# Row sums of the adjacency on TensorE in four column groups, up to five pieces ahead of the products

**Trace summary.** How to read it: one execution, slowest core, us unless ns; L and a number is a source line. 1 busy time by engine, 2 the same in 40 slices (tenths; PEclk the granted TensorE clock), 3 DMA queues, 4 the chain that set the end, 5 groups by cost and what they waited for, 6 DMA issues and landing times.

```text
span 1895.8 us, 20518 instructions
## 1 busy us (share of the span) xinstructions
PE 1575.9 (83%) x7008; PEld 1206.5 (64%) x7008; DVE 1532.6 (81%) x1415; ACT 972.5 (51%) x710; POOL 249.7 (13%) x226
## 2 busy tenths in 40 slices
PE   0455759979898886977786999999999999999997
PEld 0344646757676664755675888887765565677775
DVE  7889887749999998777877877689965777879887
ACT  0323425624444445644443776578746666556662
POOL 0000000000000001888872000000000000000110
PEclk9878979989898887988998999999999999999999
DMA  9945637730000003967956997999956678588982
GB/s 390 395 178 232 255 120 285 273 143 1 11 20 13 11 11 128 405 248 278 368 185 258 359 357 272 352 365 340 337 195 240 227 268 298 190 312 314 358 343 113
DMA packets 72533, 447.86 MB, mean 236 GB/s; under 512 B 9633, under 2 KB 14625, under 8 KB 21793
## 3 DMA queue, kind: packets, MB, share of 16 engines
q1 hardware_dynamic: 57024, 415.26, 57.9%
q10 hardware_dynamic: 11360, 23.53, 3.4%
q0 software_dynamic: 4096, 8.40, 1.3%
HBM read 436.67 MB, written 10.49 MB: 236 GB/s over the span
## 4 chain that ended last, share of the span: by engine, by line
PE 34%; DVE 27%; issue 15%; POOL 11%; ACT 4%; DMA 1%; DVEq 0%; ACTq 0%; POOLq 0%
PE ps L1136 16%; POOL gathered L387 9%; PE ps L1144 8%; DVE top_v L1027 7%; DVE top_i L1029 4%; DVE low L711 4%; PE ps L1100 4%; DVE a_sum L694 3%; DVE low L703 2%; ACT high L424 2%; PE ps L1160 2%; PE ps L1165 1%; DVE t L730 1%; ACT high L433 1%; PE ps L1070 1%
## 5 line engine op out<-in xcount | busy, mean ns | idle before, releaser
L711 DVE TENSOR_TENSOR low<-raw,high 128x2048 fp32r<-128x2048 f32 x304 | 691.5, 2311 | 174.0 <-ACT high L424 115.0
L424 ACT ACTIVATE high<-raw 128x2048 fp32r<-128x2048 f32 x304 | 570.1, 1908 | 112.5 <-PE ps L1144 97.9
L1136 PE MATMUL ps<-high,xh 128*128 128x512 f32 x1280 | 410.5, 402 | 15.8 <-ACT high L424 12.6
L1136 PE MATMUL ps<-high,xl 128*128 128x512 f32 x1280 | 399.9, 394 | 0.0
L1144 PE MATMUL ps<-low,xh 128*128 128x512 f32 x1280 | 351.9, 397 | 53.2 <-DVE low L711 53.0
L1144 PEld LDWEIGHTS ps<-low,xh 128*128 128x128 f32 x1280 | 239.8, 190 | 120.8 <-DVE low L711 69.0
L1136 PEld LDWEIGHTS ps<-high,xh 128*128 128x128 f32 x1280 | 236.6, 190 | 109.0 <-issue 51.3
L1136 PEld LDWEIGHTS ps<-high,xl 128*128 128x128 f32 x1280 | 243.1, 190 | 52.7
L387 POOL DMA_INDIRECT gathered<-scaled_rows,ids x128 | 189.9, 1483 | 51.2 <-issue 38.8
L633 ACT ACTIVATE scores<-ps 128x1024 f32<-128x1024 f32 x128 | 122.2, 1027 | 125.9 <-DVE top_i L1029 93.7
L703 DVE TENSOR_TENSOR low<-raw,high 128x2048 fp32r<-128x2048 f32 x64 | 144.8, 2289 | 44.4 <-ACT high L433 42.1
(11 more groups left out here) (179 smaller groups left out, 1310.2 us busy)
## 6 DMA issues: line engine op xcount, KB each, us to landing
raw<-at SPq DMA_DIRECT2D x396, 1024.0 KB, 5.5
xr<-x_in ACTq DMA_DIRECT2D x12, 512.0 KB
x_after<-t ACTq DMA_DIRECT2D x12, 512.0 KB, 6.8
xr<-x_after ACTq DMA_DIRECT2D x12, 512.0 KB
scaled_rows<-t ACTq DMA_DIRECT2D x4, 512.0 KB, 3.2
gathered<-scaled_rows,ids POOLq DMA_INDIRECT x128, 5.9
out<-t ACTq DMA_DIRECT2D x4, 512.0 KB, 4.4
w_sb<-w ACTq DMA_DIRECT2D x6, 64.0 KB, 9.4
```

The lines of the kernel that those rows point to most:

```text
L424: act.activation(high[:, q % HI], raw[:, slot_of(s, q)], ACT.Copy).then_inc(hi_ready, 1)
L711: TT(low[:, slot], raw[:, slot], high[:, q % HI].bitcast(F32), ALU.subtract).then_inc(lo_ready, 1)
L1136: mm(acc(p, i * BANK, BANK), x_part[:, at_tile + j, :], chunk(high[:, q % HI, j], i), start=(q, j) == (0, 0) and x_part is xh[b], stop=False)
```

**Old kernel.**

| | before |
| --- | --- |
| time, median of 3 runs | 1898.94 us |
| the profiled execution's own time | 1897.56 us |
| span of the profiled execution | 1895.8 us |
| VectorE busy | 1532.6 us (81%) |
| TensorE matmul busy | 1575.9 us (83%) |
| ScalarE busy | 972.5 us (51%) |
| DMA, mean over the span | 236 GB/s |

**Reference program.**

```python
def _lap_mul(A, x):
    d = 1.0 / jnp.sqrt(jnp.sum(A, axis=-1))
    return d[:, None] * (A @ (d[:, None] * x))

z = _lap_mul(A, x) @ W1 + b1                 # first layer: x has 4096 x 128 elements
z = jax.nn.leaky_relu(z, negative_slope=0.1)
...                                          # four nearest rows of z for each row
out = _lap_mul(S + A, x) @ W2 + b2           # S: those neighbours alone
...                                          # layers 2 to 4: products with A again
adj_norm = d_inv_sqrt[:, None] * (adj + I) * d_inv_sqrt[None, :]   # row sums again, layer 4
```

**Patch.**

`add_piece` of VectorE and the tile `a_sum` go. For each piece TensorE gets four matmuls (`sum_piece`) with 32 columns of ones, each into its own 32 rows of one PSUM bank, accumulated over the 16 pieces of a panel. They are issued up to `LEAD` = 5 pieces ahead of the products. ScalarE evicts the bank (`sum_rows`) in its queue behind the 13th piece of the panel (t = 13 of 0 to 15), and 8 small matmuls with `pick_sums` turn it into the columns of sums. The steps of `finish(SUMS, ...)` move in the queues of VectorE and ScalarE from the panel's end to the same place, the sums' columns lie in another bank (`SPARE`), and the broadcast of the row sums is done in two halves through that bank (steps 4 and 5). The core of the diff:

```diff
-LATE_ENDS[0] = [(SUMS, 3, 4)]
+LATE_ENDS[0] = [(SUMS, 3, 4), (SUMS, 3, 5)]
...
+LEAD = 5
...
-        a_sum = at_byte("a_sum", [2, JT, PW], F32, xh1_at)
+        sum_rows = at_byte("sum_rows", [BANK], F32, xh1_at)
...
-                    if q == 4:
-                        act.wait_ge(flag("sums_d_bc"), p + 1)
-                        act.activation(part(d_bc, place(s, p), PW), e1, ACT.Copy).then_inc(flag("d_bc_up"), 1)
+                    if q in (4, 5):
+                        act.wait_ge(flag("sums_d_bc"), CH * p + q - 3)
+                        act.activation(d_bc[:, p * PW + (q - 4) * BANK:p * PW + (q - 3) * BANK], ps[:, SPARE:SPARE + BANK],
+                                       ACT.Copy).then_inc(flag("d_bc_up"), 1)
...
             for p in range(PANELS):
                 for t in range(PIECES):
-                    if p > 0 and t == 4:
-                        finish(SUMS, p - 1, 4)
-                    if t == 5:
+                    if p > 0 and t in (4, 6):
+                        finish(SUMS, p - 1, 2 + t // 2)
+                    if t == 8:
                         finish(SUMS, p, 0)
                     if PIECES * p + t in STREAMED_AS:
                         high_early(STREAMED_AS[PIECES * p + t])
-                finish(SUMS, p, 1)
-                finish(SUMS, p, 3)
+                    if t == PIECES - 3:
+                        act.wait_ge(flag("summed"), PIECES * (p + 1))
+
+                        if p > 0:
+                            act.wait_ge(flag("sums_read"), p)
+                        act.activation(sum_rows[:, :], ps[:, E1:E1 + BANK], ACT.Copy).then_inc(flag("sum_rows_up"), 1)
+                        finish(SUMS, p, 1)
+                    if t == PIECES - 2:
+                        finish(SUMS, p, 3)
...
-            def add_piece(p, q):
-
-                n = PIECES * p + q
-                dve.wait_ge(loaded[n % RAW], 16 * (n // RAW + 1))
-                if q == 0:
-                    if p > 1:
-
-                        dve.wait_ge(flag("sums_read"), p)
-                    ins = dve.tensor_copy(a_sum[:, p % 2], raw[:, 0])
-                else:
-                    dve.wait_ge(flag("sums_steps"), n)
-                    ins = TT(a_sum[:, p % 2], a_sum[:, p % 2], raw[:, q % RAW], ALU.add)
-                ins.then_inc(flag("sums_steps"), 1)
             def low_early(m):
 
                 n = SMOOTHED[m][0]
                 dve.wait_ge(hi_ready, m + 1)
                 if n < SUMMED:
-                    dve.wait_ge(flag("sums_steps"), n + 1)
+                    dve.wait_ge(flag("summed"), n + 1)
                 TT(low[:, n % RAW], raw[:, n % RAW], high[:, m % HI].bitcast(F32), ALU.subtract).then_inc(lo_ready, 1)
...
-                        dve.wait_ge(flag("sums_read"), 1 + p + 1)
-                        dve.tensor_copy(part(a_rows, place(s, p), KT), ps[:, E1:E1 + KT]).then_inc(flag("a_rows_up"), 1)
-                        dve.tensor_copy(c[:, 0, :], ps[:, E1:E1 + KT]).then_inc(flag("a_rows_up"), 1)
-                        TS(c[:, 1, :], ps[:, E1:E1 + KT], L3_EPS, None, ALU.add).then_inc(flag("sums_shifted"), 1)
+                        dve.wait_ge(flag("sums_read"), p + 1)
+                        dve.tensor_copy(part(a_rows, place(s, p), KT), ps[:, SPARE:SPARE + KT]).then_inc(flag("a_rows_up"), 1)
+                        dve.tensor_copy(c[:, 0, :], ps[:, SPARE:SPARE + KT]).then_inc(flag("a_rows_up"), 1)
+                        TS(c[:, 1, :], ps[:, SPARE:SPARE + KT], L3_EPS, None, ALU.add).then_inc(flag("sums_shifted"), 1)
...
             for p in range(PANELS):
                 for t in range(PIECES):
-                    add_piece(p, t)
-                    if p > 0 and t == 0:
-                        finish(SUMS, p - 1, 3)
-                    own = [PIECES * p + t] if t < PIECES - PER_X else []
-                    if t == PIECES - 1:
-
-                        own = range(PIECES * (p + 1) - PER_X, PIECES * (p + 1))
-                    for n in own:
-                        if n in STREAMED_AS:
-                            low_early(STREAMED_AS[n])
-                finish(SUMS, p, 0)
-                finish(SUMS, p, 2)
-            finish(SUMS, 3, 3)
+                    if PIECES * p + t in STREAMED_AS:
+                        low_early(STREAMED_AS[PIECES * p + t])
+                    if t == PIECES - 3:
+                        for step in (0, 2, 3):
+                            finish(SUMS, p, step)
+                if p < PANELS - 1:
+                    finish(SUMS, p, 4)
...
-                    if q == 4:
+                    if q in (4, 5):
                         pe.wait_ge(flag("sums_diag"), p + 1)
-                        for i in range(CH):
-                            last = mm(chunk(e1, i), ones[:, :], chunk(xr, i), start=True, stop=True)
-                        last.then_inc(flag("sums_d_bc"), 1)
-                        pe.wait_ge(flag("sums_d_bc"), p + 1)
+                        if q == 5:
+                            pe.wait_ge(flag("d_bc_up"), CH * p + 1)
+                        mm(ps[:, SPARE:SPARE + BANK], ones[:, :], chunk(xr, q - 4), start=True, stop=True)\
+                            .then_inc(flag("sums_d_bc"), 1)
+                    if q == 5:
+                        pe.wait_ge(flag("sums_d_bc"), CH * (p + 1))
                         pe.sem_inc(xr_used, 1)
...
+            def sum_piece(p, t):
+
+                n = PIECES * p + t
+                pe.wait_ge(loaded[n % RAW], 16 * (n // RAW + 1))
+                if t == 0 and p > 0:
+
+                    pe.wait_ge(flag("sum_rows_up"), p)
+                for j in range(JT):
+                    for i in range(CH):
+                        row = GROUP * (CH * j + i)
+                        last = mm(ps[row:row + GROUP, E1:E1 + BANK], ones[:, 0:GROUP], chunk(raw[:, n % RAW, j], i),
+                                  start=t == 0, stop=t == PIECES - 1, tile_position=(0, row))
+                last.then_inc(flag("summed"), 1)
+
             def read_sums(p):
-                pe.wait_ge(flag("sums_steps"), PIECES * (p + 1))
-                if p > 0:
-
-                    pe.wait_ge(flag("d_bc_up"), p)
-                sums_down("sums_read", E1, a_sum[:, p % 2, 0], a_sum[:, p % 2, 1])
-
-            for p in range(PANELS):
-                for t in range(PIECES):
-                    if p > 0 and t == PIECES - PER_X:
-                        read_sums(p)
-                    n = PIECES * p + t
-                    if n in STREAMED_AS:
-                        product_early(STREAMED_AS[n])
-                    else:
-
-                        pe.wait_ge(flag("sums_steps"), n + 1)
-                        pe.wait_ge(raw_free, RAW + n)
-                        pe.sem_inc(raw_free, 1)
                 if p == 0:
                     pe.wait_ge(consts_in, 16 * 10)
-                    pe.wait_ge(consts_up, 6)
-                    read_sums(0)
-                if p < PANELS - 1:
-                    finish(SUMS, p, 4)
+                pe.wait_ge(flag("sum_rows_up"), p + 1)
+                if p > 0:
+
+                    pe.wait_ge(flag("d_bc_up"), CH * p)
+                for k in range(KT):
+                    i, at = divmod(k * P, BANK)
+                    last = mm(ps[:, SPARE + k:SPARE + k + 1], sum_rows[:, at:at + P], pick_sums[:, i:i + 1],
+                              start=True, stop=True)
+                last.then_inc(flag("sums_read"), 1)
+
+            def used_piece(p, t):
+
+                n = PIECES * p + t
+                if n in STREAMED_AS:
+                    product_early(STREAMED_AS[n])
+                else:
+                    pe.wait_ge(flag("summed"), n + 1)
+                    pe.wait_ge(raw_free, RAW + n)
+                    pe.sem_inc(raw_free, 1)
+
+            pe.wait_ge(consts_up, 8)
+            added, used, read = 0, 0, 0
+            while used < SUMMED:
+                ahead = LEAD if used in STREAMED_AS else 0
+                if added == PIECES * (read + 1) and (used == added - 1 or used + ahead >= added or used == SUMMED - PER_X):
+                    read_sums(read)
+                    read += 1
+                elif added < SUMMED and added <= used + ahead:
+                    sum_piece(*divmod(added, PIECES))
+                    added += 1
+                else:
+                    used_piece(*divmod(used, PIECES))
+                    used += 1
+                    if used % PIECES == 2 and used > PIECES:
+                        finish(SUMS, used // PIECES - 1, 4)
+                    if used % PIECES == PER_X + 1 and used > PIECES:
+                        finish(SUMS, used // PIECES - 1, 5)
```

More of the change, by code:

```diff
@@ L170, in build @@
         pick, _ = place("pick", [CH], F32)
+        pick_sums, _ = place("pick_sums", [CH], F32)
         stats, _ = place("stats", [KT, 6], F32)
@@ L176, in build @@
         E0, E1 = 4 * BANK, 6 * BANK
+        SPARE = E1 + BANK
         e0, e1 = ps[:, E0:E0 + PW], ps[:, E1:E1 + PW]
@@ L667, in _ @@
```

(23 more changed lines are left out.)

**Estimate beforehand.** VectorE paced the early stage; with its additions gone, TensorE would bound it: about 92 us, 120 us of products and sums, three panel ends, ending near 235 instead of 289.8. Taking 50 us gain, it predicted 1848 us, range 1832 to 1868.

**Outcome.** The edit saved 2.3% of the run time.

| | before | after |
| --- | --- | --- |
| time, median of 4 runs | 1899.32 us | 1856.16 us |
| the profiled execution's own time | 1897.56 us | 1858.93 us |
| span of the profiled execution | 1895.8 us | 1857.1 us |
| VectorE busy | 1532.6 us | 1391.9 us |
| TensorE matmul busy | 1575.9 us | 1633.2 us |

The ratio after to before is 0.9767, with a 95% interval of 0.9756 to 0.9779: 43 us less, where the forecast was 51 us less (1848). A fourth run of the kernel before moved its median from 1898.94 to 1899.32 us.

The account below looks back on a forecast made before the run.

Parts of the forecast that it names:

- 1.04 + 2.72 = 3.76: Early stage on TensorE: 1.04 us for a piece's sums plus 2.72 us for its product at the full clock.
- 6 to 8 us for each of three panel ends: Early stage after product 28: small matmuls and short waits at three ends of panels, estimated at 6 to 8 us each.
- The gain reaches the end nearly whole: Late pieces and later stages unchanged, so the early stage's gain should nearly all arrive; 50 us after a few us for waits.
- product 28 of the stream's pieces at about 92 us: Early stage: panel 0 bound by transfers, then panel 1 products waiting for its own sums, put product 28 at about 92 us.
- the forecast's 2.55 us: Panel 0 stays bound by the transfers at 411 GB/s, 2.55 us a piece.
- the forecast's own sum from that point: After product 28: 32 products and 32 sums on TensorE, 120 us, plus three panel ends of 6 to 8 us each.
- the 235 of the forecast: The early stage was to end near 235 us instead of 289.8.
- The other side: TensorE, stopped by waits, at half clock much of the early stage: stage end 332 us, kernel near 1941 us; slower 0.03.

**Why the prediction was right, and which term was short.**

**The main cause of the 43 us is the work taken off VectorE.** In the kernel before, VectorE bound the early stage with an addition of 2.29 us and a subtraction of 2.29 us per piece. With the additions taken out of the old kernel (8 of 2048 elements left), and its order kept, it took 1839.03 us instead of 1899.89: 60.9 us. With the additions put back on VectorE beside the sums on TensorE and the new order, the gain vanished: 1898.39 us, ratio 0.9993. The forecast argued this way, and it held. The Trainium skill, "VectorE: DVE Perf Modes", section "The TRN2 errata", gives 2291 ns for an fp32 addition of two tensors at 2048 elements; the trace agrees with 2289 ns.

**Why the change keeps 43 of the 61 us.** The sums are now TensorE's work, and TensorE bounds the stage. A piece takes it 1.00 us for the sums and 2.04 + 0.91 for the product, 3.95 us in all, where a product without sums between takes 1.81 + 0.91 = 2.72 us. The forecast said 1.04 + 2.72 = 3.76, from a product with four column groups elsewhere in the kernel; the sums were 0.04 us shorter, and the product behind the sums 0.23 us longer. The four column groups overlap: eight recorded sum matmuls finish in 1.00 us, 0.125 us each, while the broadcast of the kernel before, four recorded full-width matmuls with 512 columns, takes 1.73 us, 0.43 us each:

```profile
289.79 1.73 PE ps L1174 x4
```

The Trainium skill, "TensorEngine Tiling (Array Packing)", section "Key Properties", says that different tiles work in parallel; the trace agrees, with 0.125 against 0.43 us.

**The earlier chain is half of the gain, but only once VectorE is free.** With the chain back at the panel's end and a lead of four, the kernel took 1876.98 us: 22.9 us less than before, and 20.8 us more than with the change, as TensorE's waits for x and the evicted sums grew from 2.6 to 18.5 us. With VectorE loaded as before, an earlier place in the program was worth nothing, since the chain's own steps stood in VectorE's queue behind the additions. The forecast counted 6 to 8 us for each of three panel ends; it took the early place for granted and did not price what it saves.

**The gain reaches the end nearly whole, as forecast.** The early stage ends 43.2 us earlier (246.58 instead of 289.80), the medians are 43.2 us apart. In all six kernels the median less the stage's end is between 1609.5 and 1610.7 us. That mixes medians with the stage of one execution each: in the two profiled executions by themselves 38.7 of the 43.2 us reach the end, and the runs of one kernel spread over 4 us.

**The short term: "product 28 of the stream's pieces at about 92 us".** Pieces are counted from 0; piece 28 is the first that needs the x of panel 1 itself. Its product started at 104.79 us, 12.8 us late. Of these, 4.6 us go with the lead: TensorE's queue is worked off in order, the sums of five further pieces stand ahead of the panel's first product, each waiting for its load, and with only one piece ahead product 28 started at 100.20. The other 8.2 us stay without the long lead. In that kernel TensorE got the last piece of the panel only at 89.65 us, where 32 pieces at the forecast's 2.55 us come to 81.6; the remaining 10.5 us are about what the forecast leaves for the way from there to the product. The first sums had started at 5.96 us, and the pieces came 2.70 us apart on average from there on: the forecast priced the loads by the stretch from 10 to 50 us and states no term for their start.

**What came out right by luck.** From product 28 to the stage's end it took 141.8 us, and the forecast's own sum from that point was about 143. But a pause of 13.2 us ahead of the first product of panel 2, where the sums wait for loads again, and the longer product were in none of its terms. The panel ends cost less than was put in: the small matmuls and the wait took 1.7 us at the end of panel 2 and 3.5 us at that of panel 3, and those of panel 1 lay before product 28, where 18 to 24 us had been counted for three. With the shorter lead that pause shrank to 3.9 us and the kernel took 1845.79 us. Its stage ended at 235.16 us, the 235 of the forecast, from a product 28 that was 8.2 us late and a rest of 135.0 us: again two misses that cancel.

**The other side did not come.** The fear was TensorE at half clock for most of the stage. The granted clock was 1.00 between 138 and 240 us. It was low where TensorE waited for loads: 0.50 between 31 and 44 us, 0.69 between 50 and 90, and 0.50 between 127 and 135, behind the pause. In panel 0 that cost nothing, since the loads bound it; the first product of panel 2 took 3.60 us for its first eight matmuls instead of 2.04.

**What to carry to other kernels.**

When one engine bounds a streamed stage with two jobs per piece, moving one of them to another engine brings the job's time less what it costs there. Here the additions were worth 60.9 us where nothing took their place. With the sums on TensorE 22.9 us were left while the chain still stood at the panel's end, and 43 us with the chain placed early. An earlier place for a chain pays only if none of the queues that it passes is the late one. And a fixed lead in an in-order queue has a price where the stream starts: the first consumer waits for as many loads as the lead is long, so let the lead grow where it is needed, at the end that it is meant to hide.

**What the runs showed of the hardware.**

In the kernel after, the sums of one piece took 1.06 us between 28 and 30 us, with the granted clock at 1.00 (2.4 GHz), and 1.93 us between 31 and 44 us, at 0.50 (1.2 GHz); TensorE paused for 0.5 to 1.7 us between them. From 5 to 26 us the profile gives 1.00 although the sums took 1.93 us there too, so that the mean of 0.80 from 10 to 50 us says too much: the durations are the surer sign of the level. A product that follows the sums of another piece takes 2.04 us for its first eight matmuls, one that follows a product 1.81 us; no run here separates what makes the difference.
